# Biases of K, V and Q added on VectorE, three masked gathers left out, edge features loaded by ScalarE

**Profile.** One profiled execution on the slowest core, in us unless ns is written; L12 is line 12 of the kernel. 1 busy time (PEld: TensorE's weight loads), 2 busy tenths in 40 slices (PEclk: granted clock), 3 DMA queues, 4 the chain that ended last, 5 costly groups with the idle time before them and its releaser, 6 DMA issues.

```text
span 2106.1 us, 37800 instructions
## 1 busy us (share of the span) xinstructions
PE 1599.5 (76%) x10024; PEld 1289.2 (61%) x10024; DVE 1006.6 (48%) x2244; ACT 438.4 (21%) x1194; POOL 1573.3 (75%) x1675
## 2 busy tenths in 40 slices
PE   6997777877777777777777777778777777777775
PEld 3666666666666666566666566566666565666664
DVE  5454544444444444454455455445444444544443
ACT  3442111112112111112112121111111121111111
POOL 7767777777777777777777777777777777777775
PEclk9999877677777778777787777777777777777776
DMA  7523333333333333333333333333333333333332
GB/s 176 136 74 86 95 94 89 94 89 94 94 88 93 94 89 94 92 89 93 93 90 94 93 93 89 93 94 93 88 93 88 94 93 91 90 93 94 87 87 64
DMA packets 240690, 197.28 MB, mean 94 GB/s; under 512 B 146758, under 2 KB 212506, under 8 KB 240462
## 3 DMA queue, kind: packets, MB, share of 16 engines
q0 software_dynamic: 53248, 106.54, 19.9%
q1 hardware_dynamic: 186675, 89.62, 16.2%
q10 hardware_dynamic: 664, 0.13, 0.1%
HBM read 179.67 MB, written 16.42 MB: 93 GB/s over the span
## 4 chain that ended last, share of the span: by engine, by line
SPq 45%; DMA 18%; issue 17%; POOL 8%; PE 8%; DVE 3%; ACTq 0%; ACT 0%; POOLq 0%; DVEq 0%
DMA out<-out_win 18%; SPq L315 16%; SPq L308 9%; SPq L312 9%; POOL acc L407 7%; SPq L324 6%; SPq L298 4%; PE bank_pair L884 4%; DVE out_win L789 2%; PE bank_pair L881 2%; POOL kv L407 1%; PE wide L868 1%; SPq L323 0%; PE bank_pair L938 0%; DMA attr<-in_edge_attr 0%
## 5 line engine op out<-in xcount | busy, mean ns | idle before, releaser
L407 POOL DMA_INDIRECT acc<-kv_table,idx_slot x1200 | 1132.7, 944 | 375.8 <-issue 361.2
L407 POOL DMA_INDIRECT kv<-kv_table,idx_slot x384 | 362.3, 943 | 117.7 <-issue 114.9
L789 DVE TENSOR_TENSOR out_win<-wide,x_win 128x64 f32<-128x64 f32 x208 | 46.7, 225 | 838.7 <-DMA out<-out_win 788.2
L930 PE MATMUL wide<-ident,attr 128*128 128x128 f32 x832 | 188.6, 367 | 235.5 <-DMA attr<-in_edge_attr 233.2
L938 PE MATMUL bank_pair<-w_edge,attrT 128*128 128x128 f32 x1664 | 361.7, 385 | 0.0
L938 PEld LDWEIGHTS bank_pair<-w_edge,attrT 128*128 128x128 f32 x1664 | 310.2, 279 | 73.8 <-issue 73.8
L988 PE MATMUL wide<-msg,onehot 128*64 128x64 f32 x1664 | 157.6, 245 | 224.4 <-DVE msg L769 223.7
L973 PE MATMUL bank_pair<-q_win,onehotT 128*128 128x128 f32 x1664 | 299.0, 340 | 0.2 <-issue 0.2
L988 PEld LDWEIGHTS wide<-msg,onehot 128*64 128x64 f32 x1664 | 127.8, 153 | 265.4 <-issue 234.7
L973 PEld LDWEIGHTS bank_pair<-q_win,onehotT 128*128 128x128 f32 x1664 | 286.8, 259 | 0.4 <-issue 0.4
L930 PEld LDWEIGHTS wide<-ident,attr 128*128 128x128 f32 x832 | 120.0, 181 | 264.6 <-DMA attr<-in_edge_attr 213.1
(11 more groups left out here) (100 smaller groups left out, 1350.8 us busy)
## 6 DMA issues: line engine op xcount, KB each, us to landing
attr<-in_edge_attr SPq DMA_DIRECT2D x208, 256.0 KB
acc<-kv_table,idx_slot POOLq DMA_INDIRECT x1200
q_win<-q_table SPq DMA_DIRECT2D x416, 16.0 KB
x_win<-in_x SPq DMA_DIRECT2D x416, 16.0 KB
out<-out_win SPq DMA_DIRECT2D x416, 16.0 KB
kv<-kv_table,idx_slot POOLq DMA_INDIRECT x384
kv_table<-kvq_out SPq DMA_DIRECT2D x10, 560.0 KB
q_table<-kvq_out SPq DMA_DIRECT2D x10, 280.0 KB
```

The source lines that it names most:

```text
L407: pool.indirect_dma_start(kv[k][:, t, :], None, kv_table, bass.IndirectOffsetOnAxis(idx_slot[k][:, t:t + 1], 0)).then_inc(kv_gathered[k], 16)
L930: last = nc.tensor.transpose(attrT_ps[:, g, :], attr[s].rearrange("p h g f -> p (h g f)")[:, 2 * g * F:2 * (g + 1) * F], ident[:])
```

**Timings so far.**

| what | value |
|---|---|
| time, median of 3 | 2107.15 us (2106.9 to 2107.59) |
| profiled execution: time / span | 2107.94 / 2106.1 us |
| PE (TensorE matmul) busy | 1599.5 us, 76% |
| POOL (GpSimd) busy | 1573.3 us, 75% |
| DVE (VectorE) busy | 1006.6 us, 48% |
| ACT (ScalarE) busy | 438.4 us, 21% |
| TensorE granted clock, whole span | 0.78 of full |
| the same, 0 to 175 us / 175 to 600 us | 1.00 / 0.77 |
| PE busy, 110 to 175 us | 63.28 of 65 us |
| from one turning of gathered edges' rows to the next (131.76 to 137.01 us) | 5.25 us |
| centring a chunk (L586, L590), reciprocal (L604), mean of one | 820, 824, 208 ns |
| VectorE waiting for gathers (L617), 1850 to 2106 us | 42.2 + 10.8 us |

**Task.**

```
h  = relu(layernorm(x))
Q, K, V = h @ WQ + bQ, h @ WK + bK, h @ WV + bV      # per node
Eh = edge_attr @ WE + bE                             # per edge
score = exp(clip(sum over each head of K[src] * Q[dst] / sqrt(8) * Eh, -5, 5))
out = x + segment_sum(V[src] * score, dst)
```

**Patch.** The biases of K, V and Q come out of TensorE's products: they are loaded on all partitions, and VectorE adds them while it evicts the projected pairs, which ScalarE copied before. VectorE evicts chunk c - 3 at the end of its step c. ScalarE in place of SyncE starts the loads of the edge features, after its copy of the turned features. SyncE loads two window positions at once. The last group's edges are laid out by column, so that the repeated ones fill three whole tiles, and their gathers are left out; its last feature load comes in two parts. The products for the edge bias stay.

```diff
+REPEATED = OVERLAP - (G - 1) * P
+LAST_TILES = [(G - 1) * HALVES] + list(range(1, G * HALVES, HALVES))
...
-        NB = 3 * F + F
+        NB = F
+        b_kvq = sb("b_kvq", [P, 3 * F])
...
-            eng.dma_start(rows[FULL - lead:GP, GQ - 1, :], arr[TAIL:E].rearrange("(r e) -> r e", e=GROUP)).then_inc(loaded, 16)
+            with nc.allow_non_contiguous_dma("the repeated edges by column"):
+                eng.dma_start(rows[FULL - lead:GP - 1, GQ - 1, :].rearrange("r (p g) -> r p g", g=G),
+                              arr[TAIL:E - GROUP].rearrange("(o g p) -> o p g", o=1, g=G)).then_inc(loaded, 16)
+            eng.dma_start(rows[GP - 1:GP, GQ - 1, :], arr[E - GROUP:E].rearrange("(r e) -> r e", e=GROUP)).then_inc(loaded, 16)
...
+        def load_attr(eng, first_edge, s):
+            eng.dma_start(attr[s].rearrange("p h g f -> p h (g f)"),
+                          edge_attr[bass.ds(first_edge, SUPER), :].rearrange("(h p g) f -> p h (g f)", h=HALVES, g=G)
+                          ).then_inc(attr_loaded[s], 16)
+
+        def load_last_attr(eng, s):
+            eng.dma_start(attr[s][:, 0, :, :], edge_attr[TAIL:E - GROUP, :].rearrange("(g p) f -> p g f", p=P)).then_inc(attr_loaded[s], 16)
+            eng.dma_start(attr[s][:, 1, :, :].rearrange("p g f -> p (g f)"),
+                          edge_attr[E - GROUP:E, :].rearrange("(p g) f -> p (g f)", g=G)).then_inc(attr_loaded[s], 16)
...
-            def load_attr(first_edge, s):
-                sp.dma_start(attr[s].rearrange("p h g f -> p h (g f)"),
-                             edge_attr[bass.ds(first_edge, SUPER), :].rearrange("(h p g) f -> p h (g f)", h=HALVES, g=G)
-                             ).then_inc(attr_loaded[s], 16)
-
-            for s in range(2):
-                load_attr(s * SUPER, s)
...
-                return [sp.value_load(base_i[0:1, bass.ds(HALVES * sup + h, 1)], min_val=0, max_val=N - WINDOW) for h in range(HALVES)]
+                return nc.values_load_multi_w_load_instructions(
+                    base_i[0:1, bass.ds(HALVES * sup, HALVES)], engines=(mybir.EngineType.SP,), min_val=0, max_val=N - WINDOW,
+                    skip_runtime_bounds_check_because="clamped to 0 .. N - WINDOW on VectorE")[1]
...
-            def loads(sup, first_edge, k, store, first=False):
+            def loads(sup, k, store, first=False):
                 s = k % 2
                 if store:
                     done = window_bases(sup - STORE_LAG)
                     store_window(sup - STORE_LAG, s, 0, done[0], first)
                 base = window_bases(sup)
-                sp.wait_ge(attrT_done, sup - 1)
-                load_attr(first_edge, s)
                 sp.wait_ge(qe_done, sup - 1)
                 load_q(base, s)
...
-            def gather(sup, k, slot_used):
+            def gather(sup, k, slot_used, cols=range(TILES)):
                 pool.wait_ge(idx_staged, sup + 1 - EARLY)
                 if slot_used:
                     pool.wait_ge(msg_done, sup + 1 - UNROLL)
 
                 pool.sem_inc(gather_begun, 1)
-                for t in range(TILES):
+                for t in cols:
...
-                with pool.Fori(1, NITER) as i:
+                with pool.Fori(1, NITER - 1) as i:
                     for k in range(UNROLL):
                         gather(UNROLL * i + k, k, True)
+                for k in range(UNROLL - 1):
+                    gather(NSUPER - UNROLL + k, k, True)
+                gather(NSUPER - 1, UNROLL - 1, True, LAST_TILES)
...
-            for k, b in enumerate((bK, bV, bQ, bE)):
-                act.dma_start(b_all[:, k * F:(k + 1) * F], b.rearrange("(o f) -> o f", o=1).to_broadcast([3, F])).then_inc(bias_loaded, 16)
+            act.dma_start(b_all[:], bE.rearrange("(o f) -> o f", o=1).to_broadcast([3, F])).then_inc(bias_loaded, 16)
             act.wait_ge(zeroed, 1)
             for blk in range(2):
                 for k, w in enumerate((WK, WV, WQ)):
                     act.dma_start(w_node[blk * F:(blk + 1) * F, blk, k * F:(k + 1) * F], w).then_inc(weights_loaded, 16)
+            for k, b in enumerate((bK, bV, bQ)):
+                act.dma_start(b_kvq[:, k * F:(k + 1) * F], b.rearrange("(o f) -> o f", o=1).to_broadcast([P, F])).then_inc(node_bias_loaded, 16)
             for blk in range(2):
                 act.dma_start(w_edge[blk * F:(blk + 1) * F, blk, :], WE).then_inc(edge_weights_loaded, 16)
...
-            def keep_rows(c):
-                s = c % 2
-                if c >= 2:
-                    act.wait_ge(kv_stored[s], 32 * (c // 2))
-                    act.wait_ge(q_stored[s], 32 * (c // 2))
-                for a in range(PAIRS):
-                    pair = FIRST_PAIR[c] + a
-                    act.wait_ge(rows_done, pair + 1)
-                    nc.scalar.copy(kvq_out[:, s, 2 * a:2 * a + 2, :],
-                                   node_ps[pair % NODE_BUFS][0:NP, :, 0:3 * F]).then_inc(rows_copied, 1)
-
-            def keep_edges(j):
-                if j in SLOT_AT and 2 * RW <= SLOT_AT[j] < 4 * RW:
-                    act.wait_ge(idx_turned, GQ if SLOT_AT[j] < 3 * RW else 2 * GQ)
-                for a in range(EPAIRS):
-                    pair = FIRST_PAIR[NCHUNK + j] + a
-                    act.wait_ge(rows_done, pair + 1)
-                    nc.scalar.copy(kv[j][:, 2 * a:2 * a + 2, :],
-                                   node_ps[pair % NODE_BUFS][:, :, 0:2 * F]).then_inc(rows_copied, 1)
-
-            def keep(c):
-                if c < NCHUNK:
-                    keep_rows(c)
-                else:
-                    keep_edges(c - NCHUNK)
-
-            for c in range(NALL + 3):
+            for c in range(NALL + 2):
                 if c < NALL:
                     square(c)
                 if 1 <= c <= NALL:
                     root(c - 1)
-                if 2 <= c <= NALL + 1:
+                if c >= 2:
                     keep_hT(c - 2)
-                if c >= 3:
-                    keep(c - 3)
             nc.scalar.activation(warm_col[:], eps_col[:], ACT.Exp).then_inc(table_warm, 1)
 
-            def turned(sup, k, slot_used):
+            for s in range(2):
+                load_attr(act, s * SUPER, s)
+
+            def turned(sup, k, slot_used, ahead=True, last=False):
                 act.wait_ge(attrT_done, sup + 1)
                 if slot_used:
                     act.wait_ge(e_done, sup - 1)
                 nc.scalar.copy(attrT[k % 2][:], attrT_ps).then_inc(attrT_copied, 1)
+                if last:
+                    load_last_attr(act, k % 2)
+                elif ahead:
+                    load_attr(act, (sup + 2) * SUPER, k % 2)
                 act.wait_ge(onehotT_done, sup + 1)
...
+            def keep_rows(c):
+                s = c % 2
+                if c >= 2:
+                    dve.wait_ge(kv_stored[s], 32 * (c // 2))
+                    dve.wait_ge(q_stored[s], 32 * (c // 2))
+                for a in range(PAIRS):
+                    pair = FIRST_PAIR[c] + a
+                    dve.wait_ge(rows_done, pair + 1)
+                    nc.vector.tensor_tensor(kvq_out[:, s, 2 * a:2 * a + 2, :], node_ps[pair % NODE_BUFS][0:NP, :, 0:3 * F],
+                                            b_kvq[0:NP, None, :].to_broadcast([NP, 2, 3 * F]), ALU.add).then_inc(rows_copied, 1)
+
+            def keep_edges(j):
+                if j in SLOT_AT and 2 * RW <= SLOT_AT[j] < 4 * RW:
+                    dve.wait_ge(idx_turned, GQ if SLOT_AT[j] < 3 * RW else 2 * GQ)
+                for a in range(EPAIRS):
+                    pair = FIRST_PAIR[NCHUNK + j] + a
+                    dve.wait_ge(rows_done, pair + 1)
+                    nc.vector.tensor_tensor(kv[j][:, 2 * a:2 * a + 2, :], node_ps[pair % NODE_BUFS][:, :, 0:2 * F],
+                                            b_kvq[:, None, 0:2 * F].to_broadcast([P, 2, 2 * F]), ALU.add).then_inc(rows_copied, 1)
+
+            def keep(c):
+                if c < NCHUNK:
+                    keep_rows(c)
+                else:
+                    keep_edges(c - NCHUNK)
...
-                nc.vector.memset(dst_rel[0:OVERLAP // G, FULL, :], -1.0).then_inc(masked, 1)
+                nc.vector.memset(dst_rel[:, FULL, 0:G - 1], -1.0).then_inc(masked, 1)
+                nc.vector.memset(dst_rel[0:REPEATED, FULL, G - 1:G], -1.0).then_inc(masked, 1)
...
-            FIRST_TURN = 6
-            for c in range(NALL + 2):
+            for c in range(NALL + 3):
                 if c < NALL:
                     centre(c)
                 if 1 <= c <= NALL:
@@ -706,19 +728,22 @@
                     split_biases()
                 if c == 2:
                     constants()
+                    dve.wait_ge(node_bias_loaded, 48)
                 if c == FIRST_TURN - 1:
                     take_src()
                 if c == FIRST_TURN:
                     base_rows()
                 if FIRST_TURN < c <= FIRST_TURN + GQ:
                     relate(c - FIRST_TURN - 1)
-                if c >= 2:
```

(75 more changed lines are left out.)

**Estimate beforehand.** It took GpSimd's serial gathers to set the end, their start hanging on the preparation; 2107 + 43 (longer periods) + 5 (index and bound work) + 5 (clock) - 3 (gathers) = about 2155 us, range 2125 to 2185.

**Effect.** Change in run time: +1.0%.

The changed kernel takes 2129.78 us (median; 2129.2 to 2130.35) where the kernel before takes 2107.59 us in the same measurement: 22.2 us slower, ratio 1.0105 with a 95% interval of 1.0091 to 1.012. The profiled execution has a span of 2128.0 us, 21.9 more than before.

A forecast was written before the change was run, and what follows sets the result against it.

The forecast's parts named there:

- longer periods of ten chunks and ten groups of edges: Preparation: ten node chunks at 10.4 us for 8.44, ten edge groups about 7.6 for 5.25; adds 20 + 23 us.
- index and bound work: Preparation, on VectorE: work hidden so far would add a few us; 5 us in the sum.
- a falling clock: Preparation: TensorE, idle three us each turn, may lose granted clock, adding 5 to 20 us; 5 in the sum.
- GpSimd's gathers set the end: K and V gathers: 1,584 run one after another, hardly waiting from 114.0 us on; VectorE waits for GpSimd in the end.
- the loads moved to ScalarE and SyncE's shorter list: Main loop: worth nothing, since its 9.2 us per pass already keeps ahead of eight gathers (10.0 us).
- the used slots and not the table decide: Seventeenth gathered group needs a slot freed by the first group's messages (174.9 us), so it hangs on the preparation's end.
- the engines would take turns: Preparation: VectorE stands still while TensorE turns and projects; TensorE stands still during centring, sums and scaling.
- 10.4 us per chunk: Preparation: a node chunk's new period, 9.9 us without hand-overs, some 10.4 with them, against 8.44 before.
- The three gathers: End of the kernel: three gathers fewer save at most 3 x 1.25 = 3.7 us; counted as 3.
- The other side: Preparation: evictions overlap with TensorE after all, 25 us of bias products saved, time near 2085 us; chance of faster 0.07.

**Why the prediction had the direction right and the size wrong.**

The measured cause: the move of the K, V and Q evictions from ScalarE to VectorE. TensorE turns (transposes) chunk c before it projects chunk c - 1, and VectorE evicts chunk c - 1 only after it has scaled chunk c; so TensorE's block and VectorE's block take turns instead of overlapping. The preparation ends 26 us later (first gather into a used slot at 200.9 us, before 174.9), and GpSimd, which sets the end, carries this to the end, less three gathers. The bias part alone gave 2133.7 us against 2107.5; all the rest without it 2105.7; the full change with only TensorE's order turned 2096.0 against 2129.8. So it is the order, not the amount of VectorE's work.

The forecast of 2155 us was 25 us too high. What failed in it is the size of three terms of its sum: it counted 43 us for the longer periods of ten chunks and ten groups of edges, 5 us for index and bound work and 5 us for a falling clock. The preparation got 26.2 us longer in all, and the clock cost nothing that shows. One by one:

- That GpSimd's gathers set the end, and that the loads moved to ScalarE and SyncE's shorter list are worth nothing, was right. VectorE waited 699 us less for result stores, and without the bias part the kernel was within 0.2% of before.
- That the used slots and not the table decide (from the seventeenth gathered group on, a gather needs a slot that an earlier group's messages must free) was right for the changed kernel: its first gather of all came 12.6 us later, the first into a used slot 26.0, and the total followed the second: 26.0 - 3.7 = 22.3, measured 22.2. In the kernel before the two lay 1.0 us apart, so a preparation that only ended earlier, with the first gather where it was, could have gained about 1 us there.
- That the engines would take turns was right, and the forecast of 10.4 us per chunk was near the 10.0 measured. For the ten chunks 20 us were added to the sum, and their last projection ended 8.8 us later (117.43 for 108.66 us). A chunk before had been priced at its smallest, 8.44 us, though four of them also turn indices (0.69 us): from the second turning to the first of gathered edges the mean was 8.75. The new mean over the same nine periods is 10.01, those turnings included, since a pair of node tiles is projected in 0.82 us when pairs follow each other without bias products, not 0.94. And from the last of these turnings to the end of the last chunk's projection it was 6.3 us in place of 8.9.
- For the ten groups of edges and the index work 28 us were added, and it was 17.5 (117.43 to 190.28 us, before 108.66 to 164.06). Here too 5.25 us was the cheapest period of before; from the second group's turning to the last's the mean was 5.74, and the new one is 7.94, so 2.2 each with the side work inside. The extra for index and bound work was counted on top of that.
- For a falling TensorE clock 5 us were added. The clock did fall, to 0.50 of full, and it cost nothing that shows: the turning of five tiles has 1.30 us in the timelines of both kernels (the chain of the kernel before leaves 0.06 of it to the product ahead), and the projection of a first pair went from 0.94 to 0.96 us. The kernel with TensorE's order turned had 0.67 from 60 to 100 us and 0.56 from 100 to 160 us, and was faster than the kernel before, which had 1.00; the one with plain copies on VectorE had 1.00 and took 2180.2 us. The lower clock is not the cause of the loss.
- These terms were 11.2, 10.5 and 5 us too large, 26.7 together. The three gathers count for 3.7 (3 x 1.25) and not 3, and the forecast's terms add to 2157, not 2155; that accounts for the 25 us within a microsecond.
- The other side was put at 25 us of bias products no longer made. Those are the node chunks' (10 x 5 x 0.50); the groups of edges had 4 x 0.32 us each, 13 us more. The gain is real, but only where the products are on the path: with the evictions on VectorE it was 46.5 us, and it was smaller than the price of the turns, for evictions on VectorE with the products kept cost 72.8. With TensorE's order turned as well, the kernel came out 11.5 us under before.
- Left open: whether the three gathers save their full 3.7 us. The start of the last gather agrees with it in two kernels (22.1 us later where 26.0 - 3.7 gives 22.3; 3.1 earlier where 0.7 - 3.7 gives 3.0); the timed difference without the bias part was 1.75 us, and its interval also holds no difference. Nor was any one of the loop's changes measured alone.

**What to carry to other kernels.**

Before moving an operation to an idle engine, write down that engine's order around it and the order of its producer: if each waits for the other once per step, their times add, however idle either was. Price a period by its mean over the stage, not by its cleanest instance, and let the new and the old period hold the same side work. When such a ring appears, try the producer's order first: one swap turned 22 us of loss into 11.5 us of gain.

**What the runs showed of the hardware that was not expected.**

The halved clock hit some products and not others. Granted clock in three stretches of the changed kernel (PEclk is the number after POOL's; the columns are named in the first line):

```profile
core 0: us, PE busy (x) PEld busy (x) DVE busy (x) ACT busy (x) POOL busy (x), PEclk, DMA share, GB/s
51.03:56.73 5.70, 5.54 (x25) 3.64 (x25) 2.21 (x4) 0.70 (x1) 4.39 (x5) 0.50 0.45 93
207.00:209.00 2.00, 1.84 (x21) 1.57 (x22) 0.70 (x2) 0.20 (x1) 1.59 (x2) 1.00 0.25 66
2119.60:2122.30 2.70, 2.61 (x19) 2.26 (x20) 0.04 (x1) 0.20 (x1) 0.00 (x0) 0.50 0.03 6
```

The eight 64-column products of L1012 and of L1019 in the second and the third stretch, from the chain of waits:

```profile
207.16 0.68 PE wide L1012 x8
...
208.09 0.62 PE wide L1019 x8
```

```profile
2119.69 1.12 PE wide L1012 x8
...
2121.21 1.04 PE wide L1019 x8
```

They take 0.68 and 0.62 us at clock 1.00 and 1.12 and 1.04 us at 0.50, 1.65 and 1.68 times as long. The preparation's projections and turnings, fp32 too, don't follow the clock: 0.96 us for the first pair at 0.50 and 0.94 at 1.00, and 1.30 for five turnings at 0.50 as at 1.00 (before, and with plain copies on VectorE). The weight loads of the node projections keep their length too: 303 ns each in the changed kernel, 305 before. That these loads set the pace would fit, but no run tested it. The Trainium skill (TensorE: Matmul & The Clock Gate, the section "Wait — 56ns, not 53.3ns?") has back-to-back bf16 products spaced by their columns over the clock, so nearly twice as far apart at half clock. The 64-column products here come part of the way to that, though each takes 85 ns at full clock, about three times what the page's figures give for 64 columns (an estimate from them: 64 / 2.4 + 2.5 = 29 ns); the preparation's do not follow it at all.

Two stretches of the preparation in which TensorE was busy for nearly the same share had different clocks. With plain copies it was busy 35.65 of 50 us (71%) and had 1.00; with the order turned, 29.10 of 40 us (73%) and had 0.67, a mean over both of its levels. The first has bf16 bias products among its work and the second has none; no run shows whether that is the reason.
